# An audio tower block on one core: convolution a group ahead, projections between attention steps, row tiles for the mask

## What was changed

The convolution and its two norms of group `gc = ga + 1` run in the iteration before that of its first attention; `half` has a third argument, and the pipeline one more stage. On TensorE turning n, queries, keys and values of the first attention stand between the steps of the second, where the four convolution tiles were; the convolution comes in two halves, ahead of turning o and behind the output projection. Turning hd moves behind the first score. On VectorE the statistics, scale, shift and norm stand in the steps of the first attention. Routing (`route_top`) moves ahead. The sum with the bias BO goes to `h` in place of `h0`. The semaphores of the norms are split by norm. The mask is added to the scores by two matmuls on 64 rows each (`maskr` stationary, `identr` moving), where it was two matmuls on 128 rows (`identr` stationary, `maskr` moving).

```diff
-LINKS_A, LINKS_B = 17, 27
+LINKS_A, LINKS_B, LINKS_C = 11, 27, 6
...
-        identr = s1("identr", [P, P], F32R)
-        maskr = s1("maskr", [P, C * R, SLOT], F32R)
-        mask = s1("mask", [P, SLOT])
+        identr = s1("identr", [P, C * R, SLOT], F32R)
+        maskr = s1("maskr", [P, P], F32R)
+        mask = s1("mask", [P, P])
...
 
 
         def pipeline(eng, half):
-            half(0, None)
-            with eng.Fori(0, G - 1) as g:
-                half(g + 1, g)
-            half(None, G - 1)
+            half(0, None, 1)
+            with eng.Fori(0, G - 2) as g:
+                half(g + 1, g, g + 2)
+            half(G - 1, G - 2, None)
+            half(None, G - 1, None)
...
 
-            def half(ga, gb):
+            def half(ga, gb, gc):
                 if gb is not None:
                     mask_keys(1, gb, 0)
                     mask_keys(1, gb, 1)
                     pool.wait_ge(s_yst, PRIME + gb * 16)
                     pool.tensor_tensor(y[:], h[:], n[1][:], ALU.add).then_inc(s_y0, 1)
+                    mask_keys(1, gb, 2)
+                if ga is not None:
+
+                    pool.wait_ge(s_n[0], ga * T + T)
+                    if gb is not None:
+                        pool.wait_ge(s_y0, gb + 1)
+                    pool.tensor_tensor(h[:], h0[:], rowv[:, BO:BO + 1, :].broadcast_to([P, T, D]), ALU.add)\
+                        .then_inc(s_hbo, 1)
                 if gb is not None:
-                    mask_keys(1, gb, 2)
                     mask_keys(1, gb, 3)
-                if ga is not None:
-                    power(ga, 0)
-                    power(ga, 1)
-                if gb is not None:
-                    rms_power(gb, 0)
                 if ga is not None:
                     mask_keys(0, ga, 0)
                     mask_keys(0, ga, 1)
                 if gb is not None:
+                    rms_power(gb, 0)
                     pool.wait_ge(s_y0, gb + 1)
                     pool.wait_ge(s_rt, PRIME + gb * 2 + 1)
                     pool.tensor_tensor(y[:], y[:], rt[:], ALU.add).then_inc(s_y1, 1)
+                if gc is not None:
+                    power(gc, 0)
                 if ga is not None:
-
-                    pool.wait_ge(s_n, ga * (2 * T) + T)
-                    pool.tensor_tensor(h0[:], h0[:], rowv[:, BO:BO + 1, :].broadcast_to([P, T, D]), ALU.add)\
-                        .then_inc(s_hbo, 1)
                     mask_keys(0, ga, 2)
                     mask_keys(0, ga, 3)
+                if gc is not None:
+                    power(gc, 1)
                 if gb is None:
...
-            def half(ga, gb):
+            def half(ga, gb, gc):
                 A, Bh = ga is not None, gb is not None
                 if Bh:
                     exps(1, gb, 0)
                     evac_v(gb)
+                if A:
+                    evac_n(0, ga)
+                if A and not Bh:
+                    act.wait_ge(s_setup, 7)
+                    evac_q(0, ga)
+                if Bh:
                     for j in range(T):
                         evac(1, gb, j)
                         if j + 1 < T:
                             exps(1, gb, j + 1)
+                        if A and j == 1:
+                            evac_q(0, ga)
                     evac_o(1, gb)
                     squares(gb, 0)
-                if A:
-                    evac_n(0, ga)
-                    if not Bh:
-                        act.wait_ge(s_setup, 7)
-                    evac_q(0, ga)
                 if A and not Bh:
 
...
-            def conv(g, j):
-                if isinstance(g, int):
+            def conv(g, two):
+
+                if isinstance(g, int) and g == 0:
                     pe.wait_ge(s_fold, 1)
-                elif j == 0:
-                    pe.wait_ge(s_k, g * 4)
-                    pe.wait_ge(s_lgs, g)
-                elif j == 2:
-
-                    pe.wait_ge(s_rt, PRIME + (g - 1) * 2)
-                pe.wait_ge(s_x[j], g * 16 + 16)
-                project(ps[:, 4 + j, 0:D], lambda c: xT[:, j, c, :], lambda c: convw[:, c, :], XC).then_inc(s_conv, 1)
+                elif two == 0:
+
+                    pe.wait_ge(s_v0, (g - 1) * 4 + 4)
+                for j in (2 * two, 2 * two + 1):
+                    pe.wait_ge(s_x[j], g * 16 + 16)
+                    mm = project(ps[:, 6 + two, D * (j % 2):D * (j % 2) + D], lambda c: xT[:, j, c, :],
+                                 lambda c: convw[:, c, :], XC)
+                mm.then_inc(s_conv, 1)
 
             def turn_n(a, g):
-                pe.wait_ge(s_n, g * (2 * T) + T * (a + 1))
+                pe.wait_ge(s_n[a], g * T + T)
                 if a:
                     pe.wait_ge(s_oT_a, g * 4 + 2)
-                turn(n[a], 0, s_nT_ps)
+                else:
+
+                    past(pe, s_k, g * 4)
+                    past(pe, s_lgs, g)
+                turn(n[a], 0 if a else 4, s_nT_ps)
 
             def queries(a, g):
                 pe.wait_ge(s_nT_a, g * 4 + 2 * a + 2)
+                if a == 0:
+                    past(pe, s_rt, PRIME + (g - 1) * 2)
                 if a == 0 and isinstance(g, int):
...
                 else:
-                    pe.wait_ge(s_v0, g * 4 + 4)
+                    pe.wait_ge(s_k, g * 4 + 2)
                 bank = score_bank(a, g, j)
                 for u in range(U):
-                    pe.matmul(ps[:, bank + u, :], identr[:], maskr[:], start=True, stop=False, skip_group_check=True)
+                    rows = slice(P // U * u, P // U * (u + 1))
+                    pe.matmul(ps[:, bank + u, :], maskr[rows, :], identr[rows, :, :], start=True, stop=False,
+                              skip_group_check=True)
                 pe.wait_ge(s_km, g * 8 + k + 1)
...
-            def half(ga, gb):
+            def half(ga, gb, gc):
                 A, Bh = ga is not None, gb is not None
                 if Bh:
                     score(1, gb, 0)
...
                 if not A:
                     score(1, gb, 1)
                 if A:
-                    conv(ga, 0)
+                    turn_n(0, ga)
                 for j in range(T):
                     if Bh:
                         turn_p(1, gb, j, 0)
...
                         weigh(1, gb, j, 0)
                         weigh(1, gb, j, 1)
                     if A and j + 1 < T:
-                        conv(ga, j + 1)
+                        (queries, keys, values)[j](0, ga)
+                if gc is not None:
+                    conv(gc, 0)
+                if A and Bh:
+
+                    pe.wait_ge(s_k, ga * 4 + 2)
+                    place_rows(gb, 4)
                 if Bh:
                     turn_o(1, gb)
                 if not A:
 
                     pe.wait_ge(s_oT_a, gb * 4 + 4)
-                    place_rows(gb)
+                    place_rows(gb, 0)
                 if Bh:
                     project_o(1, gb)
-                if A:
-                    turn_n(0, ga)
-                    queries(0, ga)
-                if A and Bh:
-                    place_rows(gb)
-                if A:
-                    keys(0, ga)
-                    values(0, ga)
-                if Bh:
-                    pe.wait_ge(s_hd, gb + 1)
-                    if A:
-                        pe.wait_ge(s_k, ga * 4 + 2)
-                    turn(hd, 4, s_hdT_ps)
+                if gc is not None:
+                    conv(gc, 1)
                 if not Bh:
                     pe.wait_ge(s_setup, 7)
                 if A:
...
                 if not Bh:
                     score(0, ga, 1)
                 if Bh:
+                    pe.wait_ge(s_hd, gb + 1)
                     if A:
-                        pe.wait_ge(s_v0, ga * 4 + 4)
+                        pe.wait_ge(s_placed, gb + 1)
+                    turn(hd, 4, s_hdT_ps)
                     ups(gb, 0)
                 for j in range(T):
                     if A:
...
                     pe.wait_ge(s_k, ga * 4 + 3)
                     route(ga)
 
+            for two in range(2):
+                conv(0, two)
             pipeline(pe, half)
 
...
-            dve.tensor_copy(identr[:], ident[:]).then_inc(s_setup, 1)
+            low_half, high_half = (ident[:, SLOT * s:SLOT * s + SLOT].unsqueeze(1).broadcast_to([P, C * R, SLOT])
+                                   for s in range(2))
+            dve.tensor_tensor(identr[:], low_half, high_half, ALU.add).then_inc(s_setup, 1)
             dve.wait_ge(s_w[0], 32)
             dve.tensor_scalar(qscale[:], colv[:, MEVEN:MEVEN + 2], QSCALE, None, ALU.mult).then_inc(s_const, 1)
-            dve.tensor_copy(maskr[:], mask[:].unsqueeze(1).broadcast_to([P, C * R, SLOT])).then_inc(s_setup, 1)
+            dve.tensor_copy(maskr[:], mask[:]).then_inc(s_setup, 1)
...
-            def conv_rows(g, tiles_of):
-                for j in tiles_of:
-                    dve.wait_ge(s_conv, g * T + j + 1)
```

(140 more changed lines are left out.)

1 line of the change is left out of this document (removed).

## The program it belongs to

```python
# tok: convolution of stride 2, plus the mean of both rows, norm with gamma and beta
x = einsum('btki,oik->bto', xb, conv_w) + conv_b
x = x + xb.mean(axis=2)
h = layernorm(x) * ln_gamma + ln_beta
# attn: 16 heads of 16, causal
h = h + (softmax(mask(q @ k.T / 4)) @ v) @ Wo.T + bo        # q, k, v of layernorm(h)
# ffn on n = layernorm(h)
d = n + rmsnorm(attention(n) @ wo, attn_norm_w)
dense = d + rmsnorm((silu(d @ w1) * (d @ w3)) @ w2, ff_norm_w)
sparse = rmsnorm(sum_of_top_2(probs, silu(n @ ew1) * (n @ ew3) @ ew2), moe_norm_w)
return h + dense + sparse
```

## Baseline

| | before |
|---|---|
| median time | 1329.13 us |
| the profiled execution, its time | 1330.78 us |
| its span | 1328.9 us |
| TensorE matmul busy (PE) | 1186.9 us, 89% |
| VectorE busy (DVE) | 706.2 us, 53% |
| ScalarE busy (ACT) | 439.0 us, 33% |
| GpSimd busy (POOL) | 386.9 us, 29% |
| granted TensorE clock, mean | 0.945 |
| chain that ended last | PE 73%, DVE 13%, ACT 7%, issue 4% |

### Its profile

How to read it: one execution, slowest core, us unless ns; L and a number is a source line. 1 busy time by engine, 2 the same in 40 slices (tenths; PEclk the granted TensorE clock), 3 DMA queues, 4 the chain that set the end, 5 groups by cost and what they waited for, 6 DMA issues and landing times.

```text
span 1328.9 us, 23301 instructions
## 1 busy us (share of the span) xinstructions
PE 1186.9 (89%) x7616; PEld 895.8 (67%) x7617; DVE 706.2 (53%) x1754; ACT 439.0 (33%) x931; POOL 386.9 (29%) x428
## 2 busy tenths in 40 slices
PE   3878999899989998998999899989977899999966
PEld 2546677677767776776677677767756677777742
DVE  3425744764475357445644754474445366666626
ACT  0413323332433233223323322433232244444423
POOL 1401413150314023221503150323115523333433
PEclk8869999899989998999999899989986999999988
DMA  7001000000000000000000000000033133333346
GB/s 279 1 0 33 9 25 16 32 32 0 16 32 32 0 30 18 32 16 32 20 12 16 32 32 0 16 0 32 0 143 100 52 106 104 108 106 109 115 158 236
DMA packets 38910, 70.82 MB, mean 53 GB/s; under 512 B 6174, under 2 KB 28513, under 8 KB 36961
## 3 DMA queue, kind: packets, MB, share of 16 engines
q1 hardware_dynamic: 27456, 46.19, 10.6%
q0 software_dynamic: 6672, 17.45, 3.5%
q10 hardware_dynamic: 4752, 6.82, 1.4%
HBM read 44.00 MB, written 27.48 MB: 54 GB/s over the span
## 4 chain that ended last, share of the span: by engine, by line
PE 73%; DVE 13%; ACT 7%; issue 4%; DMA 1%; POOL 1%; DVEq 0%; ACTq 0%; POOLq 0%; SPq 0%
PE ps L702 20%; PE ps L860 7%; PE ps L798 5%; PE ps L851 5%; PE ps L781 5%; PE ps L1021 5%; PE ps L813 4%; PE ps L852 4%; PE ps L853 4%; PE ps L1063 2%; PE ps L998 2%; PE ps L1000 2%; PE ps L999 2%; PE ps L772 2%; DVE scores L1133 2%
## 5 line engine op out<-in xcount | busy, mean ns | idle before, releaser
L1160 DVE SCALAR_TENSOR_TENSOR gate<-gate,ps 128x512 f32<-128x512 f32 x64 | 44.0, 687 | 182.3 <-ACT gate L566 182.3
L396 POOL TENSOR_TENSOR vare<-mv,epsv 128x4 f32<-128x4 f32 x24 | 4.8, 200 | 441.2 <-DVE mv L1112 441.2
L527 ACT ACTIVATE pT<-ps 128x512 f32<-128x512 f32 x128 | 76.4, 597 | 166.5 <-PE ps L798 166.5
L702 PE MATMUL ps<-nT,attnw 128*128 128x512 f32 x256 | 119.6, 617 | 7.0 <-ACT nT L532 7.0
L860 PE MATMUL ps<-w,hidT 128*128 128x256 f32 x512 | 124.0, 385 | 0.4 <-DVE hidT L1164 0.4
L1131 DVE TENSOR_REDUCE mx<-ps 128x16 f32<-128x1024 f32 x64 | 78.2, 1223 | 73.7 <-PE ps L781 73.7
L851 PE MATMUL ps<-hdT,w 128*128 128x512 f32 x256 | 109.8, 429 | 7.0 <-DVE hdT_low L1361 4.1
L415 POOL TENSOR_TENSOR kM<-kT,colv 128x512 f32<-128x512 f32 x64 | 65.9, 1041 | 156.9 <-DVE kT L1151 75.1
L798 PE MATMUL ps<-ident,probs 128*128 128x128 f32 x512 | 83.3, 286 | 30.3 <-ACT pT L527 12.4
L520 ACT ACTIVATE probs<-scores 128x1024 f32<-128x1024 f32 x64 | 67.7, 1057 | 119.9 <-DVE scores L1133 119.9
L860 PEld LDWEIGHTS ps<-w,hidT 128*128 128x128 f32 x512 | 94.2, 190 | 14.4 <-DVE hidT L1164 0.8
(11 more groups left out here) (154 smaller groups left out, 2306.6 us busy)
## 6 DMA issues: line engine op xcount, KB each, us to landing
m<-sent SPq DMA_DIRECT2D x72, 130.0 KB, 2.1
xT<-in_x SPq DMA_DIRECT2D x32, 256.0 KB, 4.0
zg<-back SPq DMA_DIRECT2D x8, 1024.0 KB, 6.4
wu_whole<-in_ew SPq DMA_DIRECT2D x1, 4096.0 KB, 12.7
my<-y_mid SPq DMA_DIRECT2D x32, 128.0 KB, 2.5
out<-my ACTq DMA_DIRECT2D x16, 252.0 KB
y_mid<-y SPq DMA_DIRECT2D x7, 512.0 KB, 2.9
attnw<-in_attn_w ACTq DMA_DIRECT2D x1, 2048.0 KB, 11.3
```

The costliest lines, as they stand in the source:

```text
L527: act.activation(pT[:, c, :], ps[:, 2, :], ACT.Copy).then_inc(s_pT_a, 1)
L702: mm = pe.matmul(dst, left(c), right(c), start=(c == 0), stop=(c == chunks - 1))
```

## Timing with the edit

Faster: a run takes 1.2% less time than it did.

| | before | after |
|---|---|---|
| median time | 1329.95 us (1328.52 to 1331.1, 4 runs) | 1313.62 us (1312.13 to 1317.42, 4 runs) |
| ratio, 95% interval | | 0.9882 [0.9857, 0.9907] |
| span of the profiled execution | 1328.9 us | 1315.3 us |
| granted clock, mean | 0.945 | 0.945 |

What follows compares the result with a forecast made beforehand. TensorE was taken to bound nearly all of an iteration; 3.2 + 2.8 + 1.6 - 2.1 - 1.0 - 0.3 = 4.2 us less, 29 us over seven, some 2 us lost in the first: 1302 us, range 1286 to 1319 us.

Steps and rivals of the forecast that it cites:

- 4.2 us less for each iteration: Whole loop iteration of about 123 us: waits, clock loss and mask time saved, less what is given back, 4.2 us net.
- 2.6 us from the new order: Each of seven loop iterations: the new order of work, without the mask tiles, saves 2.6 us.
- 1.6 us from the mask tiles: Score steps: two 64-row mask matmuls overlap, 0.2 us for each of eight pairs, 1.6 us an iteration.
- the waits for o: Second attention's last steps: waits of 1.25 and 0.81 us go; with those for nT and n some 3.2 us.
- the low clock around the output projection: Around the second attention's last steps: most of the clock loss of some 3 us goes, counted as 2.8 us.
- against 2.1 us: Between turning hd and the first up-projection pass: the wait of 0.40 us grows by about 2.1 us.
- against 1.0: Ahead of the first transposes of probabilities: a shorter filler costs 1.0 us an iteration.
- the 0.3 us for an evacuation ahead of pT: Evacuating nT ahead of pT costs 0.3 us an iteration.
- the strongest way to end slower: Up-projections at a lower clock, norm steps delaying gated products, mask tiles not overlapping: iteration 3.4 us longer, about 1353 us; slower 0.08.
- The first one loses some 2 us: First loop iteration: more convolution is exposed, which costs some 2 us.

## Review

### Why the prediction was right in direction and range, and 12 us too low

- **Main cause of the outcome.** The loop gives 31.6 us and the first iteration takes 19.2 us back (profiled spans 1328.9 and 1315.3 us). Both are read from the starts of one step that comes once for each group in the same place, turning o, the transposes of the first attention's result. Between two of them an ordinary iteration went from 123.4 to 119.2 us; the first of them starts at 89.9 us where it was 70.8. In the loop most of the gain is TensorE's clock. Around the second attention's output projection it no longer falls, and with the new order alone the same matmuls of an iteration took 112.6 us in place of 115.4 (granted clock 1.00 for 0.97); its waits shrank by 0.7 us. With the mask tiles alone the kernel took 1324.1 us (0.9956), with the new order alone 1327.8 and 1326.2 us (0.9982 and 0.9963), with both 1313.6 and 1316.9 us (0.9882 and 0.9894).
- **"4.2 us less for each iteration": measured 4.2 us in the ordinary one, with terms off that cancelled, which is luck.** Forecast were 2.6 us from the new order and 1.6 us from the mask tiles. With the new order and the old mask an iteration took 119.9 us, 3.5 us less: the waits for o (1.25 and 0.81 us), n (0.40) and nT (0.74) went as said, and the low clock around the output projection too. What was given back was smaller: the wait for hdT_low (the rounding rest of the transposed input of the up-projections) grew from 0.40 to 1.64 us and one for hd came (0.26 us with the old mask, 0.48 with both changes), against 2.1 us; the wait for v went from 0.88 to 1.73 us, against 1.0; and the 0.3 us for an evacuation ahead of pT, the transposed probabilities, never came.
- **"1.6 us from the mask tiles": right where the clock stays up, too much where it falls.** A score step with its transposes fell from 2.09 to 1.85 us, 1.9 us for eight. In the one iteration of the changed kernel in which TensorE's clock never fell, 1.6 us of it shortened the iteration (118.3 us for 119.9); in most of the others 0.7 us or less, because the clock fell once, in the first up-projection or behind the wait for v. The first of these is a part of what I had named as the strongest way to end slower.
- **"The first one loses some 2 us": the step that failed.** It lost 19.2 us. Of these 7.1 us are the convolution of group 1, which the last iteration of the loop no longer has. But 12 us are new. While group 0's attention runs alone there are no up-projections to fill, and VectorE's order of work is then the path: group 1's statistics, scale, shift and norm stand between the scores and the results that TensorE waits for. From the first mask to turning o it takes 34.5 us, where it took 24.6; VectorE is busy for 28.1 us of it (7 us of that the collision told next), where it was for 14.1, and TensorE's clock is 0.65 for 0.89, so that its matmuls alone take 3.1 us longer. I had sized those steps only in the loop, where VectorE is half idle. With them behind that attention, and GpSimd's inverse roots too, the stretch took 28.4 us. So they cause 6.1 of the 9.9 us, the collision told next among them; what the other 3.8 us are was not isolated, but this run had a new wait of 2.64 us behind a collision of its own. The kernel took 1311.9 us, for the chain then delayed the next norm by 3.8 us.
- **A collision that I did not see: 2.8 us of it.** GpSimd's two subtractions for w13_low, the rounding rest of the up-projection weights (9.1 us), used to run beside reductions of PSUM; now they ran beside four norm instructions, which took 8.33 us in place of 1.37 us. With the subtractions held back behind them the stretch from the first mask to turning o took 31.7 us for 34.5, and the kernel took 1310.8 us (0.9861). The Trainium skill, page "SBUF — State Buffer", section "Who interferes with whom", says that a VectorE tensor_scalar or copy in a two-port mode and a GpSimd instruction exclude each other for a whole instruction, and that a reduction does not contend. The traces do not show the mode; for the rest they agree: 8.33 us for four tensor_scalar, 4.25 us for a copy of 8 values, and 1.2 us for reductions beside the same subtractions.
- **The last iteration, which the sum had left out.** It has no convolution, so it should have fallen to 119.2 - 7.1 = 112.1 us; it took 116.9 us. The half convolution was also what covered the chain to hd, and without it TensorE waited 3.94 us for hd and then ran the up-projection at the lower clock (0.50).

By the profiled spans the forecast missed by 13.8 us: 10.1 in the first iteration (12.1 for 2) and 4.9 in the loop, less 1.2 that the stretch behind the loop gave. Of the 4.9 us in the loop the last iteration makes 4.8. The 3.7 us that a gap cost in the third are about made up by others that gained more than 4.2 us, among them one that the old order had run in 124.6 us. By the medians it missed by 12 us; the profiled execution was the longest of its four (1317.42 us). Whether the mask tiles and the order are worth more together than apart stays open: the timed parts sum to 0.6 to 0.8%, the whole is 1.1 to 1.2%.

### What to carry to other kernels

A pipeline that is made one stage deeper moves work into the first iteration, where the other half that hid it is missing: price that iteration from its own rows, engine by engine, and the last one too. Time saved on the bounding engine pays only where nothing else sets the next moment; with the mask tiles alone, in an iteration in which the output projection ran at the upper clock, this only lengthened the wait for the next norm from 0.40 to 2.89 us. And when instructions move on one engine, look at what the others run beside them at the new time.

### What the runs showed of the hardware that was not expected

- **Gaps at the start of a loop iteration.** In the new order an iteration sometimes begins with 2.6 to 2.9 us in which TensorE waits for nothing that the profile shows, followed by a stretch at the lower clock, 3.6 to 4.3 us in all. The packets of the queue that brings instructions go with their number: 16 in both profiles of the old order, without a gap; 22 in two profiles of the new order without one; 31, 32 and 32 in three with one; 49 in one with three. The new order's program for TensorE is longer, since it has one more iteration written out. That the gap is a fetch of instructions is the likely reading and was not isolated.
- **The clock can fall behind small waits, and behind the same waits it can stay.** With both changes the first up-projection of an iteration stands behind waits of 0.5 and 1.64 us. Over four profiles of that kernel and its variants it ran at a granted clock of 0.59 to 0.62 (over 4.2 us) in 13 of 24 iterations, and at 1.00 in 11. With the larger mask matmul between the waits, and 0.26 and 1.64 us of wait, it was 0.59 in 1 of 12. So the waits alone do not decide it; what does was not isolated.
- **Two 64-row float32r matmuls of 512 columns pass in the time of one of 128 rows:** 0.33 us for the pair, where two of 128 rows took 0.64 us (from starts in the timeline). The Trainium skill, page "TensorE: Matmul & The Clock Gate", section "Part 3: Packing small matmuls — row/col tiling", says that matmuls in different row groups run at the same time; the trace agrees. But 0.17 us of the gain is lost in the transposes ahead (0.36 to 0.53 us), and 0.24 us is left for a step of 2.09 us.
